# Decoder layer on eight cores: rows only centred before the self-attention products, the norm factor carried by the rotary tables and values, a finer first load

## The diff under test

The rows are only centred (mean subtracted) and not multiplied by the norm factor. The factor 1/sqrt(var + eps) of each row multiplies the four rotary tables (on VectorE, once) and the self-attention's values as they leave PSUM. The centring, the turning and the copies out of PSUM are done in two halves of 256 columns: ScalarE copies the first half out of one bank, VectorE the second out of another. The constants are loaded in two pieces, the identity first and the tables after the self Q weights; the first two chunks of the self Q weights (256 KB each) are loads of their own with semaphores of their own, and the products wait for one chunk at a time.

```diff
         def _(sp):
+            first, src = slot(LOADS[0])[0], loads["SQ"]
             sp.dma_start(acc[:], x).then_inc(s_x, 16)
-            sp.dma_start(cst[:], consts).then_inc(s_const, 16)
+            sp.dma_start(ident, consts[:, 0:P]).then_inc(s_ident, 16)
+            sp.dma_start(chunk(first, 0), src[0][:, 0:D]).then_inc(s_first, 16)
+            sp.dma_start(chunk(first, 1), src[0][:, D:2 * D]).then_inc(s_ring[0][0], 16)
+            sp.dma_start(first[:, 2 * D:4 * D], src[1]).then_inc(s_ring[0][1], 16)
+            sp.dma_start(cst[:, P:NCONST], consts[:, P:NCONST]).then_inc(s_const, 16)
             for i, (kind, g) in enumerate(LOADS):
+                if i == 0:
+                    continue
...
-            pe.wait_ge(s_const, 16)
+            pe.wait_ge(s_ident, 16)
+            pe.wait_ge(xc_first, 1)
+            transposes(row, bJ, 2, xt_first)
             pe.wait_ge(xn_done, 1)
-            transposes(row, bJ, EC, x_t)
-            pe.wait_ge(x_out, 1)
-            plain_product(bW[:], ("SQ", 0), xT, p_sq)
+            transposes(row[:, 2 * P:4 * P], bT, 2, x_t)
+            r, s, loaded = slot(("SQ", 0))
+            for e in range(EC):
+                if e == 0:
+                    pe.wait_ge(xo_first, 1)
+                    pe.wait_ge(s_first, 16)
+                elif e < EC - 1:
+                    pe.wait_ge(s[e - 1], loaded)
+                if e == 2:
+                    pe.wait_ge(x_out, 1)
+                i = mm(bW[:], chunk(xT, e, P), chunk(r, e), start=e == 0, stop=e == EC - 1)
+            i.then_inc(p_sq, 1)
...
-            act.wait_ge(x_t, 1)
-            copy(xT[:], bJ[:]).then_inc(x_out, 1)
+            act.wait_ge(xt_first, 1)
+            copy(xT[:, 0:2 * P], bJ[:, 0:2 * P]).then_inc(xo_first, 1)
...
             stats(0, acc)
-            moments(0)
-            normalise(0).then_inc(xn_done, 1)
+            dve.wait_ge(st_done, 1)
+            v.bn_aggr(mv[:, 0:2], st6[:, 0:6]).then_inc(mv_done, 1)
+            dve.wait_ge(mv_done, 1)
+
+            v.tensor_scalar(row[:, 0:2 * P], acc[:, 0:2 * P], mv[:, 0:1], None, ALU.subtract).then_inc(xc_first, 1)
+            v.tensor_scalar(row[:, 2 * P:4 * P], acc[:, 2 * P:4 * P], mv[:, 0:1], None, ALU.subtract).then_inc(xn_done, 1)
+            v.tensor_scalar(veps[:, 0:1], mv[:, 1:2], EPS, None, ALU.add).then_inc(ve_done, 1)
+            dve.wait_ge(x_t, 1)
+            v.tensor_copy(xT[:, 2 * P:4 * P], bT[:, 0:2 * P]).then_inc(x_out, 1)
+            dve.wait_ge(s_const, 16)
+            dve.wait_ge(rstd_done, 1)
+            tables = cst[:, C_COSQ:C_COSQ + 4 * SD]
+            v.tensor_scalar(tables, tables, rstd[:, 0:1], None, ALU.mult).then_inc(tab_done, 1)
...
-            dve.wait_ge(s_const, 16)
+            dve.wait_ge(tab_done, 1)
             dve.wait_ge(p_sq, 1)
...
-                v.tensor_copy(blocks(vpad[:, b * P:(b + 1) * P], TILES)[:, :, b * SD:(b + 1) * SD],
-                              blocks(bO[:, P + b * TILES * SD:P + (b + 1) * TILES * SD], TILES)).then_inc(v_self, 1)
+                v.tensor_scalar(blocks(vpad[:, b * P:(b + 1) * P], TILES)[:, :, b * SD:(b + 1) * SD],
+                                blocks(bO[:, P + b * TILES * SD:P + (b + 1) * TILES * SD], TILES),
+                                rstd[:, 0:1], None, ALU.mult).then_inc(v_self, 1)
```

More of the change, by code:

```diff
@@ L148, in build @@
         s_pb = [sem(f"posbias_loaded{g}") for g in range(GROUPS)]
+        s_ident, s_first = sem("identity_loaded"), sem("first_chunk_loaded")
         s_out = sem("out_stored")
@@ L158, in build @@
         xn_done, x_t = sem("x_normalised"), sem("x_transposed")
+        xc_first, xt_first, xo_first, tab_done = (sem(n) for n in (
+            "first_half_centred", "first_half_transposed", "first_half_evacuated", "tables_scaled"))
         hid, hadd = sem("hidden"), sem("hidden_added")
```

## The program it belongs to

```python
x = x + attn(_layernorm(x), Wq, Wk, Wv, Wo)          # 32 query heads, 8 key/value heads of 16, causal
x = x + xattn(_layernorm(x), ctx_4096, mask, ...)    # 32 heads of 128, position bias, rmsnorm inside
x = x + ffn(_layernorm(x), weight, bias, lora_A, lora_B, lora_start_indices)

def _layernorm(x, axis=-1, eps=1e-05):
    m = jnp.mean(x, axis=axis, keepdims=True)
    v = jnp.var(x, axis=axis, keepdims=True)
    return (x - m) / jnp.sqrt(v + eps)
...
    q = (x @ Wq.T).reshape(b, t, H, DH).transpose(0, 2, 1, 3)
    k = (x @ Wk.T).reshape(b, t, HKV, DH).transpose(0, 2, 1, 3)
    v = (x @ Wv.T).reshape(b, t, HKV, DH).transpose(0, 2, 1, 3)
    q = q * cos + _rotate_half(q) * sin
    k = k * cos + _rotate_half(k) * sin
    scores = jnp.einsum('bhgtd,bhkd->bhgtk', qg, k) / math.sqrt(DH)
    scores = jnp.where(causal[None, None, None], scores, jnp.finfo(jnp.float32).min)
    attn = jax.nn.softmax(scores, axis=-1)
    ctx = jnp.einsum('bhgtk,bhkd->bhgtd', attn, v)
```

## The kernel as it stood

| what | value |
|---|---|
| time, median of 3 runs (lowest to highest) | 166.76 us (166.56 to 185.06) |
| the profiled execution's own time | 167.13 us |
| its span on the slowest core (core 7); all cores | 165.1 us; 163.9 to 165.1 us |
| PE busy | 151.4 us, 92% |
| DVE, ACT, POOL busy | 63%, 47%, 47% |
| chain that ended last, by engine | PE 64%, DVE 14%, POOL 12%, DMA 4%, issue 3% |
| HBM read | 40.75 MB, 248 GB/s over the span |
| first loads in order of issue | x 256 KB, constants 162 KB, self Q weights 2 x 512 KB, self K and V weights 2 x 256 KB |

### One profiled run, no edit

One profiled execution on the slowest core, in us unless ns is written; L12 is line 12 of the kernel. 1 busy time (PEld: TensorE's weight loads), 2 busy tenths in 40 slices (PEclk: granted clock), 3 DMA queues, 4 the chain that ended last, 5 costly groups with the idle time before them and its releaser, 6 DMA issues.

```text
span 165.1 us, 2869 instructions; the slowest of 8 cores (163.9 to 165.1 us)
## 1 busy us (share of the span) xinstructions
PE 151.4 (92%) x1060; PEld 129.1 (78%) x1060; DVE 103.9 (63%) x169; ACT 77.1 (47%) x197; POOL 77.8 (47%) x69
## 2 busy tenths in 40 slices
PE   0289899999999999999999999999999999988973
PEld 0135799989699966798699999979899988867652
DVE  0402729668855470589920477786675798997973
ACT  3001258957936515019002519746272998661410
POOL 4200014060606140198950053967585699799540
PEclk9999999999999999999999999999999999999999
DMA  4899999999999999299998999999999960000001
GB/s 122 216 308 316 342 341 332 325 344 333 338 294 288 313 340 320 62 249 307 290 330 270 392 335 301 332 341 328 261 321 333 344 247 0 4 0 2 0 0 64
DMA packets 12654, 41.20 MB, mean 250 GB/s; under 512 B 1648, under 2 KB 2032, under 8 KB 12512
## 3 DMA queue, kind: packets, MB, share of 16 engines
q1 hardware_dynamic: 12640, 41.02, 77.2%
HBM read 40.75 MB, written 0.26 MB: 248 GB/s over the span
## 4 chain that ended last, share of the span: by engine, by line
PE 64%; DVE 14%; POOL 12%; DMA 4%; issue 3%; ACT 1%; SPq 0%; DVEq 0%; POOLq 0%; ACTq 0%
PE bank L329 31%; DVE WL L236 6%; PE bank L318 6%; POOL WL L236 5%; DMA ring<-in_wSQ 4%; PE bank L289 4%; PE bank L456 3%; POOL wsum L1006 3%; PE bank L308 3%; PE bank L482 2%; PE bank L301 2%; PE bank L304 2%; POOL cP L969 2%; DVE WL L909 2%; PE bank L495 1%
## 5 line engine op out<-in xcount | busy, mean ns | idle before, releaser
L236 POOL TENSOR_TENSOR WL<-ring,WH 128x512 fp32r<-128x512 f32 x32 | 47.3, 1501 | 44.5 <-ACT WH L565 44.5
L236 DVE TENSOR_TENSOR WL<-ring,WH 128x512 fp32r<-128x512 f32 x32 | 34.6, 1110 | 1.5 <-ACT WH L565 1.5
L565 ACT ACTIVATE WH<-ring 128x1024 fp32r<-128x1024 f32 x32 | 31.7, 1049 | 0.0
L329 PEld LDWEIGHTS bank<-cT,ring 128*128 128x128 f32 x256 | 29.3, 192 | 1.0 <-issue 0.8
L329 PE MATMUL bank<-cT,ring 128*128 128x128 f32 x256 | 30.1, 276 | 0.0
L329 PE MATMUL bank<-xT,ring 128*128 128x128 f32 x256 | 29.8, 275 | 0.0
L329 PEld LDWEIGHTS bank<-xT,ring 128*128 128x128 f32 x256 | 29.4, 192 | 0.6 <-DVE V L704 0.3
L969 POOL TENSOR_TENSOR cP<-cP,crec 128x512 f32<-128x512 f32 x8 | 8.8, 1096 | 21.3 <-DVE crec L853 21.3
L565 ACT ACTIVATE KT<-bank 128x512 f32<-128x512 f32 x8 | 4.8, 598 | 20.3 <-PE bank L329 20.2
L593 ACT ACTIVATE sP<-sP,smax 128x128 f32<-128x128 f32 x32 | 12.4, 390 | 2.7 <-DVE smax L716 2.6
L637 ACT ACTIVATE cP<-cP,cmax 128x128 f32<-128x128 f32 x32 | 12.4, 391 | 1.9 <-DVE cmax L845 1.8
(11 more groups left out here) (119 smaller groups left out, 233.1 us busy)
## 6 DMA issues: line engine op xcount, KB each, us to landing
ring<-in_wK SPq DMA_DIRECT2D x16, 512.0 KB, 13.9
ring<-in_wV SPq DMA_DIRECT2D x16, 512.0 KB, 13.1
ring<-in_wQ SPq DMA_DIRECT2D x16, 512.0 KB, 12.6
ring<-in_wO SPq DMA_DIRECT2D x16, 512.0 KB, 16.1
pb<-in_posbias SPq DMA_DIRECT2D x8, 256.0 KB, 13.0
ring<-in_wSQ SPq DMA_DIRECT2D x2, 512.0 KB, 7.5
ring<-in_wSO SPq DMA_DIRECT2D x2, 512.0 KB, 15.2
ffn_w<-in_ffn SPq DMA_DIRECT2D x1, 1024.0 KB, 19.1
```

The costliest lines, as they stand in the source:

```text
L236: e_.tensor_tensor(chunk(WL[j % SETS], e, n), chunk(r, e, n), chunk(WH[j % SETS], e, n).bitcast(F32), ALU.subtract)\
L329: i = mm(chunk(out, h, P), chunk(r, e)[:, h * P:(h + 1) * P], chunk(rhs, e, P), start=(e, h) == (0, 0), stop=(e, h) == (EC - 1, GH - 1))
L565: return nc.scalar.activation(dst, src, ACT.Copy)
```

## Timing with the edit

The edit saved 0.52% of the run time.

The changed kernel takes 166.37 us (median of 21 runs) against 167.22 us for the kernel before, measured beside it in as many: the ratio is 0.9948, with a 95% interval of 0.9935 to 0.996. So it is about 0.85 us faster, a little over half of the 1.6 us that was forecast (the forecast of 165.2 us started from 166.76 us, the median of the first three runs of the kernel before). In some executions the cores of one die showed a lower granted clock (about 0.84 in place of 1.00) and the kernel took some 11% longer; ratios, single times and spans by core leave these executions and dies out everywhere, the medians over all runs do not. The span of the slowest core fell from 165.1 to 164.3 us.

What follows compares the result with a forecast made beforehand. The prediction took the head to be bound by the row path (8.52 us) and the first self Q weights (8.58 us). Starting the first Q matmul 1.6 us earlier, the rest unchanged, gave likeliest 165.2 us, range 163.9 to 166.5.

Steps and rivals of the forecast that it cites:

- 1.6 us that was forecast: Kernel head: gain from the first self Q matmul starting near 7.1 us in place of 8.71, expected to reach the end.
- xT's first half ready near 6.6 us: Row path at the head: without variance-plus-epsilon, POOL power and half the row, transposes and copy, xT's first half ready then.
- The first Q matmul starts near 7.1 in place of 8.71: Weight path at the head: waiting for 576 KB in place of 930 KB, a gain of 1.6 us.
- The rest follows at its old length: After the first Q matmul: length unchanged, since the low clock slows the supply need too; the 1.6 us gain stays.
- Folding the factor into tables and values adds one small DVE instruction beside idle time: Norm factor moved to rotary tables and self-attention values: one small VectorE instruction added, beside idle time.
- The chain runs mostly on PE with no later load in it, so a shift of the first Q matmul should reach the end: From the Q matmuls to the end: mostly TensorE work, no later load in the chain, so the 1.6 us gain carries through.
- within 2%: Whole kernel: time within 2% of the kernel before, chance 0.90; faster by over 2% 0.07, slower 0.03.
- the way to the other side: Head: six small loads share queues, first or third chunk late, clock rises later; loses about 1 us, time 167.8 us.

## Afterwards

### Why the prediction was wrong, and what of it held

**The main cause of the measured outcome.** The head became faster as intended: over the eight cores the first rotary instruction, which marks the end of the self Q product, came 1.76 us earlier in the mean (13.02 for 14.78 us). Of that, 1.0 us was given back within the next 11 us, at a wait that the kernel before did not have. In its one stream ScalarE splits the first cross-attention V weights before it does the first self-attention exponentials. In the kernel before it reached the two halves of these weights at 23.0 and about 24.1 us on the slowest core, core 7, and found them landed since 21.3 and 22.6. In the changed kernel it was free for them at 20.8 us, and they landed at 22.3 and 23.6. The exponentials, the transpose that TensorE makes of them and V's first product stood behind that wait: the product started only 0.75 us earlier in the mean (30.13 for 30.88 us), and from there to the end every core took 133.4 to 133.7 us, before as after. The 0.75 us are 0.46% of the span, and the ratio of 0.9948 is hardly more. On the slowest core alone the sum is the same: the first rotary instruction came 2.29 us earlier (13.20 for 15.49), the distance from it to V's first product grew by 1.44 us (17.54 for 16.10), and 0.85 us were left.

That the wait for these weights is the cause, and not something later, was shown twice, by the mean core (the mean of all cores' spans; 163.46 us in the changed kernel). With the 1 MB load that stands in front of them left out, the mean core of the changed kernel fell by 0.84 to 1.02 us (162.62 and 162.44 for 163.46), and the kernel before fell by 0.2, about the runs' uncertainty (164.10 ± 0.19 for 164.33 ± 0.11). The changed kernel's own figure comes from another session than these; the kernel before gave 164.24 and 164.33 us in the two sessions of the experiments. With every load and all work kept and only the exponentials on ScalarE, and a mask and copy step on VectorE, put ahead of their parts of the split, the mean core fell by 0.8 us (162.64). By the time of the whole kernel it was not shown (see the slowest core, below).

**"xT's first half ready near 6.6 us": right.** On the slowest core it was at 6.72 (6.34 and 0.38 long).

**"The first Q matmul starts near 7.1 in place of 8.71": right, and a little low.** It was 6.78 on that core and 6.63 in the mean, a gain of 1.9 and 2.1 us. The first chunk was estimated at 6.5 to 7.2 us, and landed anywhere from 4.7 to 6.7.

**"The rest follows at its old length": wrong in detail, nearly right in sum.** From the first Q matmul to the first rotary instruction it was 6.4 us in the mean where it had been 6.1. Where the first chunk landed by 5.2 us, the second came at 8.2 to 9.0, and TensorE waited for it and for the second half of the weights, 1.21 and 1.19 us on core 7. There TensorE's switch to its full rate, which also came sooner, made up for it. Two rows of the weight loads' timeline before, core 7, and two after:

```profile
13.97 0.34 PEld L318 LDWEIGHTS bank<-ring,xT 128*128 128x128 f32 x1 [0.52 <-issue]
14.79 0.19 PEld L318 LDWEIGHTS bank<-ring,xT 128*128 128x128 f32 x1 [0.48 <-issue]
```

```profile
11.21 0.34 PEld L432 LDWEIGHTS bank<-ring,xT 128*128 128x128 f32 x1 [0.52 <-issue]
12.06 0.20 PEld L432 LDWEIGHTS bank<-ring,xT 128*128 128x128 f32 x1 [0.52 <-issue]
```

Up to the second row of each pair the loads came every 0.85 us and took 0.34; from it on they came every 0.43 us and took 0.19. The long steps ended at 12.06 us in place of 14.79, 2.7 us sooner, while TensorE's work had begun 1.2 us sooner (transposes at 5.64 for 6.80). The granted clock in the profile stands at 1.00 in every microsecond from 3 to 16 us of both, which would be the level of 2.4 GHz, so this column doesn't show the switch and the spacing does. The Trainium skill, "TensorE: Matmul & The Clock Gate", section "What's actually happening", says that the array's default is the throttled state at 1.2 GHz and that activity releases it to 2.4 GHz; the spacing, 0.85 to 0.43 us, agrees with that factor of two.

**"Folding the factor into tables and values adds one small DVE instruction beside idle time": right.** It took 0.25 us at 11.11 on core 7, and VectorE then waited 1.83 us for the Q product.

**"The chain runs mostly on PE with no later load in it, so a shift of the first Q matmul should reach the end": this step failed.** The chain of waits lists the last wait at each step and not the ones that ended just before it. A load that lands ahead of its use is not in the chain, and it becomes the chain as soon as its use moves forward by more than that slack. The slack of the second half of V's weights was 1.5 us on core 7 (22.6 for about 24.1) and 0.3 to 1.4 us on the others, 0.8 in the mean (ScalarE's start on the pair plus the 1.06 us of one half, less the landing), and the use moved forward by 1.8 us in the mean and 2.3 on core 7. That the slow rate of TensorE at the head would put off the need for weights didn't help, since the switch to the full rate came 2.7 us sooner as well. The page of before showed the sign, DMA at 9 (90% or more) in nearly every slice up to the 32nd: where the supply runs flat out, the work behind it can be moved forward only by its slack.

**The landings moved too, but not shown to be by the finer loads.** In the traced execution of the changed kernel the second half of V's weights, after the same 5.3 MB (the sum of the loads up to them), landed 0.4 us later in the mean (22.9 for 22.6 us) and 1.1 us later on core 7. DMA by stretches, core 7, before and then after (stretch, its length in us, granted clock, busy share, GB/s):

```profile
3.00:4.00 1.00, 1.00 0.79 225
4.00:5.00 1.00, 1.00 0.64 57
5.00:6.00 1.00, 1.00 0.85 213
6.00:7.00 1.00, 1.00 0.72 250
7.00:8.00 1.00, 1.00 1.05 311
```

```profile
3.00:4.00 1.00, 1.00 0.97 353
4.00:5.00 1.00, 1.00 0.06 21
5.00:6.00 1.00, 1.00 0.51 39
6.00:7.00 1.00, 1.00 0.83 111
7.00:8.00 1.00, 1.00 1.01 260
```

Both have a hole behind the first pieces; on this core it is deeper and longer in the changed kernel, and from 3 to 8 us 784 KB are moved in place of 1056 (the sums of the five stretches). At some 330 GB/s that is 0.8 us of the 1.1. But other traces speak against a rule. The kernel before with the finer loads alone landed that half at 22.1 us in the mean, the changed kernel with the exponentials first, whose loads are the changed kernel's, at 22.5, and the changed kernel with the old loads at 22.4. So the finer loads are not shown to slow the supply; one execution of each kernel was traced, and the landings differ by as much between the two kernels that have the same loads. An estimate for core 7 from its rows: had both halves landed at 21.3 and 22.6 as before, the second half would have been split 1.1 us sooner, and only some 0.4 us of the 1.44 would have been given back. In the mean over the cores 0.6 of the 1.0 us would have remained by the same reckoning, which is the loss by slack alone.

**The parts of the change.** With the new row path but the old loads the mean core was at 164.08 us, and with the new loads but the old row path at 163.91, against 164.24 to 164.33 with neither and 163.46 with both: about 0.2 and 0.4 us alone, 0.8 together. Each path hid behind the other: the weights of the kernel before landed within 0.1 us of the turned rows on the slowest core (8.58 and 8.52 us).

**The slowest core.** The metric is the slowest of eight, and the heads are unequal: in the traced executions the first rotary instruction of the eight cores spread over 1.2 us in the kernel before, 2.1 in the changed kernel and 4.0 with the exponentials first. Where the wait was taken away the mean core gained 0.8 to 1.0 us but the slowest of a die's four only 0.15 to 0.75 (each ± 0.2 to 0.3), and with the exponentials first the whole time was not distinguishable from the changed kernel's (0.9968, interval 0.9935 to 1.0002). One core with a late chunk sets the time: in the traced execution with the exponentials first, one of the two slowest cores had the first chunk at 8.8 us, the other the second at 9.5, and their first rotary instruction came at 14.7 and 15.1. So even without the wait the full forecast, 165.2 us, is not shown to be reachable; the one best time was 165.39 us. How much of this spread is the chance of the memory traffic of eight cores that read the same weights, no run here separates.

The forecast of "within 2%" held, and the way to the other side that was named (a first chunk that lands late) happened on single cores only; the time forecast for it, 167.8 us, was not reached.

### What to carry to other kernels

A gain at the head of a kernel whose loads run flat out is worth at most the slack of the loads that follow: before costing it, compare the landing time of each of the next loads with the time of its first use, and not only the chain. If one engine takes a streamed weight in order, work that doesn't need the weight and that others wait for should stand ahead of it in that engine's stream; here this shortened the mean core by 0.8 us, but not the whole kernel beyond its uncertainty. And where the metric is the slowest of several cores, a change is judged by its latest core; the mean of the cores is the finer instrument to find the mechanism.

### What the runs showed of the hardware

- VectorE's 128x512 fp32 subtract-and-multiply, from and to SBUF, ended 0.27 to 0.29 us after the last GpSimd clearing that stood beside it, on all eight cores of four kernels. With one clearing of 0.52 us, begun 0.09 us before it, it took 0.71 to 0.72 us; with a further 1.84 us of clearing straight behind that (two instructions) it took 2.50 us. The Trainium skill, "SBUF — State Buffer", section "SBUF: two separate sides", says of the port pair that the two engines share that it is "an **exclusive lock**, not a bandwidth split"; the 1.8 us lost, as long as the further clearing, agrees with it. So part of the 0.72 us in the kernel before looks like such a wait too, though no run takes that clearing away alone; in the changed kernel the two halves of the row (0.35 us each) were done before it began.
- A load's landing doesn't follow its place in the order of issue alone. The first chunk of 256 KB, third in the order, landed at 4.7 to 6.7 us in one execution, and the cores that had it first had the second one last (8.2 to 9.0 us, for 6.7 to 7.4 on the others).
- On core 7 of the changed kernel the loads moved 21 to 260 GB/s in each microsecond between 4 and 8 us, against 217 to 401 in each from 8 to 24 us, with the DMA engines reported busy for 0.51 and 0.83 of the stretches in which they moved 39 and 111 GB/s.
